# Batch 1's first attention beside batch 0's later layers, and one merged order of events

### What does this kernel compute?

```python
x = x + _L0_attn_ref(_layernorm(x), Wq, Wk, Wv, Wo)              # causal, 16 heads of 16
x = x + _L0_ffn_ref(_layernorm(x), W_up, W_gate, W_down)         # ternary weights, 256 -> 1024 -> 256, silu gate
x = x + _L1_attn_ref(_layernorm(x), w_qkv, b_qkv, w_out, b_out)  # one head of 256, not causal
x = x + _L1_ffn_ref(_layernorm(x), gate_w, gate_b, ...)          # 16 experts of 176, top 4, and a shared one
```

### What was edited?

The functions that list the events are replaced by ten streams (weight preparation, attention without its scores, scores, their transposed form, two kinds of turning, values, later layers, routing, experts) and a string that says from which stream the next event comes. In that string batch 1's first attention lies between the events of batch 0's feed-forward and second attention. No expert event comes before the last product of batch 1's first attention, `wo`. Batch 1's first attention gets tiles of its own, which lie in the memory of the expert weights and activations; so the first raw expert weights are loaded after its last `st`, and the first split of them waits for `wo`. It also uses all four PSUM slots, as batch 0 does, without the slot in which the feed-forward's sum is held. The statistics of the layer norms get a third set, and `zinv` a second one.

```diff
+def attention(b):
+    events = [("x_stats", b), ("pads", b), ("x_norm", b), ("turn", b, 0), ("qk", b, 0), ("qk", b, 1), ("v", b)]
+    return events + [("ering",)] * (b == 1) + [("tz", b), ("wo", b)]
...
+def streams():
...
+    return {
+        "W": preparation(),
+        "A": [e for b in range(B) for e in attention(b)],
+        "S": scores,
+        "X": [("st", b, p, u) for b, p in pairs for u in range(TJ)],
+        "K": [("tkq", b, p) for b, p in pairs],
+        "Q": [("tsq", b, p) for b, p in pairs],
+        "V": [(kind, b, g) for b, g in groups for kind in ("pv", "to")],
+        "L": [e for b in range(B) for e in layers(b)],
+        "R": [(kind, b) for b in range(B) for kind in ("tl", "route", "tp2")],
+        "E": [e for n in range(STEPS) for e in expert_events(n)],
+    }
+MERGE = (
+    "AAAWWAWWAAWWAWWWKKWSSSSSSSKQSXSSXXKSSQXSSXXKSSXSSSSXVSSQQSXSXKXXSKVQSXSSXXSXVSSSXSQXSSXKXXVSXSXQSXVX"
+    "XXSVQXXWXXXVVAWAWLLALAALALLAAAKKSLSSSSKLLQSSSXLLSSXLLQKSXSSXLXSSLLQKSSSXLSSXLXVSXLLSQSSKLLSXLSXLSSS"
+    "SLXKXXLXLQVXQLVSXKVLLXXSSSXLXSSLSSLXXLSXLSLQLLQVXXXLXXXXXAVVLVALAELREEREEELEEERLEEEELLLEEEEELLLEEEEE"
...
 def program_order():
...
+    left = {name: iter(events) for name, events in streams().items()}
+    return [("first_load",)] + [next(left[name]) for name in MERGE]
...
+ATTENTION = ("turn", "qk", "v", "tkq", "tsq", "s", "st", "pv", "to", "tz", "wo")
+def alone(e):
+    if e[0] in ("tern", "cb", "vo"):
+        return True
+    if e[0] in ("logits", "tl", "tp2"):
+        return False
+    return e[1] == 0 or e[1] == 1 and e[0] in ATTENTION and (e[0] != "turn" or e[2] == 0)
...
+                ways = 4 if alone(e) else 2
                 n += 1
+            if n % ways == sums:
+                n += 1
...
+        with ExitStack() as before:
+            sb("kept", [P, 2, KH, T], F32R, before)
+            pt_b = sb("pt_b", [P, 2, PT_AT[TJ]], F32, before)
+            vh_b = sb("vh_b", [P, TJ, NH, 32], F32, before)
+            xn_b = sb("xn_b", [P, TJ, D], F32, before)
+            ot_b = sb("ot_b", [P, T], F32, before)
+            q2_b = sb("q2_b", [P, 2, T], F32R, before)
+            q1_b = sb("q1_b", [P, 2, T], F32R, before)
+            keys_b = sb("keys_b", [P, 4, T], F32R, before)
+        with ExitStack() as before:
+            sb("kept_too", [P, 2, KH, T], F32R, before)
+            xt_b = sb("xt_b", [P, 2, KH, T], F32R, before)
         xe = sb("xe", [P, 2, 2, KH, T], F32R)
         w13 = sb("w13", [P, R13, 8, P], F32R)
...
                 elif kind == "ering":
-                    sp.wait_ge(l_vector, value(VE, ("tern", 2)))
-                    sp.wait_ge(l_psum, value(PE, ("cb",)))
+                    sp.wait_ge(l_psum, value(PE, ("st", 1, NP - 1, TJ - 1)))
                     for n in range(2):
                         load_raw13(n)
                         load_raw2(n)
...
                 elif kind == "w13s":
                     n = e[1]
                     act.wait_ge(raw13_loaded[n % 2], 16 * (n // 2 + 1))
+                    if n == 0:
+                        act.wait_ge(l_psum, value(PE, ("wo", 1)))
...
+                            if n == 0:
+                                for old in LAST_ALONE:
+                                    wait_read(old)
```

More of the change, by code:

```diff
@@ L51, with preparation @@
 PE, SC, VE, GP = range(4)
[L57 to L98, removed]
+def preparation():
+    return [("split0",), ("wsplit", 1), ("abs", 0), ("tern", 0), ("abs", 1), ("wsplit", 2), ("tern", 1), ("wsplit", 3),
+            ("wsplit", 4), ("abs", 2), ("tern", 2), ("vo",), ("cb",)]
@@ L99, in layer_events, with layers @@
+def attention(b):
+    events = [("x_stats", b), ("pads", b), ("x_norm", b), ("turn", b, 0), ("qk", b, 0), ("qk", b, 1), ("v", b)]
+    return events + [("ering",)] * (b == 1) + [("tz", b), ("wo", b)]
+def layers(b):
+    events = [("ln", b, 1), ("turn", b, 1)]
     for m in range(FM + 2):
         if m < FM:
-            add("up", b, m)
+            events.append(("up", b, m))
         if 1 <= m <= FM:
-            add("hl", b, m - 1)
+            events.append(("hl", b, m - 1))
         if m >= 2:
-            add("down", b, m - 2)
@@ L106, in layer_events @@
[L106 to L152, removed]
+            events.append(("down", b, m - 2))
@@ L155, in expert_events @@
+    return events + [("x2", b), ("ln", b, 2), ("bias", b), ("turn", b, 2), ("qk1", b, 0), ("qk1", b, 1), ("v1", b),
+                     ("s1", b, 0), ("s1", b, 1), ("ri", b), ("tp", b, 0), ("tp", b, 1), ("out1", b), ("ln", b, 3),
+                     ("turn", b, 3), ("logits", b)]
 def expert_events(n):
-    out = [("e", n, 0)]
+    out = [("w13s", 0)] if n == 0 else []
+    out.append(("e", n, 0))
     if 2 <= n < CHUNKS + 2:
@@ L166, in expert_events @@
     return out
-BESIDE = {
[18 rows of a table removed]
-def program_order():
[L192 to L198, removed]
+def streams():
+    scores, pairs, groups = [], [(b, p) for b in range(B) for p in range(NP)], [(b, g) for b in range(B) for g in range(NG)]
+    for b, p in pairs:
+        scores += [("s", b, p, u) for u in range(TJ)] + [("aux", b, p)]
+    return {
[12 more added lines that the diff above has]
+    "AAAWWAWWAAWWAWWWKKWSSSSSSSKQSXSSXXKSSQXSSXXKSSXSSSSXVSSQQSXSXKXXSKVQSXSSXXSXVSSSXSQXSSXKXXVSXSXQSXVX"
+    "SXXSVQXXWXXXVVAWAWLLALAALALLAAAKKSLSSSSKLLQSSSXLLSSXLLQKSXSSXLXSSLLQKSSSXLSSXLXVSXLLSQSSKLLSXLSXLSSS"
+    "SLXKXXLXLQVXQLVSXKVLLXXSSSXLXSSLSSLXXLSXLSLQLLQVXXXLXXXXXAVVLVALAELREEREEELEEERLEEEELLLEEEEELLLEEEEE"
+    "LEEELLEEELEELLEEEEEEEELEELEEEEEEELEEEEEEEEEELEEEELLEELELEEELLEEELEELEELEEEELEELLAELEELEEEELEEEEELEEE"
+    "EELLEEELLEEELEEEEELELAEELAARREEAAEEERKKESSESSEEAESSSEESSSEKKEEQQESXESSEESSSEESSEXXEEXXEXXEEKQEXSSEES"
+    "SEESSSEVKESXEXSEXXEQQEKVEXSEXSSESXEXVKESSEXSSEXXEQVEXXESSEXSEXXEVQEXSESXXEQXEXXEVXEXVEVAEEAEEELELELL"
+    "LLELLLLLEALLLELELLLLLELLELLLLELEELLELELLLLLLELLELEEALLAELARREEAAAKKESSESSESERKEQEESSESSSEEXSEXXEKQES"
+    "SEEXSESXSESSEXXEKQEXVSSESSESXEXSSEXXEEKQESXEXXESSEQKVEXSESSSESSEKVXEXSSEXQEXXEQVEXSEXXESSEVXSEXXEQXE"
+    "XXEEXXEVVEVAEAEELEELEELLLLLELLLLELLLELLLLLELLLLLELLELEELLELELLLLLELLLELEELLELEREREREEEEEEEEEEEEEEEEE"
+    "EEEEEEEEEEEEEEEEEEEEEEEEEEEEEEEEEEEEEEEEEEEEEEEEEEEEEEEEEEEE")
+def program_order():
+    left = {name: iter(events) for name, events in streams().items()}
+    return [("first_load",)] + [next(left[name]) for name in MERGE]
 def signals(e):
@@ L255 @@
         "vo": (1, 1), "out1": (0, 4), "logits": (1, 0), "tp2": (1, 0), "cb": (0, 1)}
+ATTENTION = ("turn", "qk", "v", "tkq", "tsq", "s", "st", "pv", "to", "tz", "wo")
[5 more added lines that the diff above has]
+    return e[1] == 0 or e[1] == 1 and e[0] in ATTENTION and (e[0] != "turn" or e[2] == 0)
 def slots():
     slot, held, had = {}, {}, {}
-    n = 0
+    n, sums = 0, None
     for e in ORDER:
[L263 to L273, removed]
-            n += 1
[L275 to L285, removed]
+        if e[0] == "x2":
+            sums = None
+        if e[0] == "down" and e[2] > 0:
+            slot[e] = sums
+        elif e[0] in READ or e[0] in ("down", "tl"):
+            ways = 4 if alone(e) else 2
+            n += 1
+            if n % ways == sums:
+                n += 1
+            slot[e] = n % ways
+            held[e] = had.get(slot[e])
+            had[slot[e]] = e
+            if e[0] == "down":
+                sums = slot[e]
+    return slot, held, [had[i] for i in (2, 3) if i in had]
+SLOT, HELD, LAST_ALONE = slots()
 def program(nc, t, out):
@@ L309, in program @@
             ones = sb("ones", [P, P], F32, early)
+            abssum = sb("abssum", [P, 3], F32, early)
+            tnhalf = sb("tnhalf", [P, 3], F32, early)
+        with ExitStack() as before:
[10 more added lines that the diff above has]
+            xt_b = sb("xt_b", [P, 2, KH, T], F32R, before)
         xe = sb("xe", [P, 2, 2, KH, T], F32R)
@@ L371, in program @@
         ptr = sb("ptr", [P, 2, TJ, T], F32R)
[L373 to L376, removed]
+        stats = sb("stats", [P, 3, TJ, 6])
+        mv = sb("mv", [P, 3, TJ, 2])
+        vareps = sb("vareps", [P, 3, TJ])
+        rstd = sb("rstd", [P, 3, TJ])
         negm = sb("negm", [P, 2, TJ, 2])
-        zinv = sb("zinv", [P, TJ, 4])
+        zinv = sb("zinv", [P, 2, TJ, 4])
         nm1 = sb("nm1", [P, TJ])
@@ L441, in bank_of, with second, statistics_of, pairs_pt @@
             return 2 * SLOT[e]
+        def second(b):
+            return int(b == 1)
+        pt_of, vh_of, xn_of, ot_of, q2_of, q1_of, keys_of, xt_of = ((m, m_b) for m, m_b in (
+            (pt, pt_b), (vh, vh_b), (xn, xn_b), (ot, ot_b), (q2, q2_b), (q1, q1_b), (keys, keys_b), (xt, xt_b)))
         def to_xt(b, n):
-            return xe[:, b % 2] if n == 3 else xt
+            return xe[:, b % 2] if n == 3 else xt_of[second(b)] if n == 0 else xt
+        def statistics_of(e):
+            return 0 if e[0] in ("x_stats", "x_norm") else 2 if e[0] == "wo" or e[0] == "ln" and e[2] == 1 else 1
         def normed(b, n):
```

(95 more changed lines are left out.)

5 lines of the change are left out of this document (1 added, 4 removed), and 18 rows, old and new, of the table BESIDE.

### What did one profiled run look like?

One profiled execution on the slowest core, in us unless ns is written; L12 is line 12 of the kernel. 1 busy time (PEld: TensorE's weight loads), 2 busy tenths in 40 slices (PEclk: granted clock), 3 DMA queues, 4 the chain that ended last, 5 costly groups with the idle time before them and its releaser, 6 DMA issues.

```text
span 972.2 us, 15738 instructions
## 1 busy us (share of the span) xinstructions
PE 889.9 (92%) x5872; PEld 710.3 (73%) x5872; DVE 528.4 (54%) x1002; ACT 447.7 (46%) x773; POOL 441.5 (45%) x500
## 2 busy tenths in 40 slices
PE   5487688799999999999999999999999999979996
PEld 4354566577766788787666888887776888868885
DVE  4874454577543655666643656766453746642332
ACT  5355233255656455444555443444556444424442
POOL 3322151236758593623436363423435453435654
PEclk9789797799999999999999999999999999989999
DMA  7000000055554532446334422435444322467773
GB/s 247 1 2 1 22 20 14 33 144 192 177 175 142 179 120 87 174 113 197 124 113 147 154 74 67 122 90 185 130 131 130 120 86 67 144 190 232 247 238 114
DMA packets 55275, 120.13 MB, mean 124 GB/s; under 512 B 5600, under 2 KB 14560, under 8 KB 55200
## 3 DMA queue, kind: packets, MB, share of 16 engines
q1 hardware_dynamic: 55200, 119.13, 38.9%
HBM read 96.63 MB, written 22.41 MB: 122 GB/s over the span
## 4 chain that ended last, share of the span: by engine, by line
PE 76%; DVE 12%; POOL 5%; ACT 4%; issue 2%; DMA 1%; POOLq 0%; DVEq 0%; SPq 0%; ACTq 0%
PE ps L1354 24%; PE ps L1368 12%; PE ps L1094 11%; PE ps L1238 5%; PE ps L1102 5%; PE ps L1200 4%; PE ps L1186 3%; PE ps L1167 3%; PE ps L1310 2%; DVE negm L788 2%; PE ps L1248 2%; DVE xn L696 2%; PE ps L1116 1%; PE ps L1175 1%; POOL ys L659 1%
## 5 line engine op out<-in xcount | busy, mean ns | idle before, releaser
L1354 PE MATMUL ps<-xe,w 128*128 128x512 f32 x1152 | 300.3, 402 | 1.1 <-DVE gx L919 0.7
L1354 PEld LDWEIGHTS ps<-xe,w 128*128 128x128 f32 x1152 | 207.2, 189 | 50.5 <-issue 4.7
L659 POOL TENSOR_TENSOR ys<-rx,ys 128x512 fp32r<-128x512 f32 x96 | 124.0, 1292 | 151.3 <-ACT ys L1071 151.0
L1368 PE MATMUL ps<-w,ys 128*128 128x256 f32 x1152 | 159.9, 289 | 9.1 <-DMA w<-w_split 4.7
L1368 PEld LDWEIGHTS ps<-w,ys 128*128 128x128 f32 x1152 | 148.9, 193 | 18.0 <-issue 6.3
L788 DVE TENSOR_REDUCE negm<-ps 128x2 f32<-128x256 f32 (+3 forms) x128 | 102.8, 820 | 79.2 <-PE ps L1175 78.7
L617 POOL TENSOR_SCALAR_AFFINE_SELECT pt<-pt 128x256 f32<-128x256 f32 x128 | 54.6, 431 | 157.7 <-ACT pt L998 156.7
L666 POOL TENSOR_TENSOR rx<-gx,routing 128x512 f32<-128x512 f32 x88 | 114.3, 1299 | 24.2 <-POOL ys L659 14.0
L998 ACT ACTIVATE pt<-ps 128x1024 f32<-128x1024 f32 (+3 forms) x128 | 87.5, 707 | 77.4 <-PE ps L1186 77.4
L907 DVE SCALAR_TENSOR_TENSOR rx<-tx,rx 128x512 f32<-128x512 f32 x88 | 64.8, 737 | 97.7 <-POOL rx L666 84.9
L1064 ACT ACTIVATE hx<-ps 128x512 f32<-128x512 f32 x88 | 52.3, 594 | 74.8 <-PE ps L1354 74.7
(11 more groups left out here) (155 smaller groups left out, 1249.6 us busy)
## 6 DMA issues: line engine op xcount, KB each, us to landing
w<-w_split SPq DMA_DIRECT2D x72, 512.0 KB, 4.4
routing<-routing_kept SPq DMA_DIRECT2D x88, 256.0 KB
w<-w_split SPq DMA_DIRECT2D x72, 256.0 KB, 3.6
w_split<-w SPq DMA_DIRECT2D x24, 512.0 KB, 4.3
raw<-w_in SPq DMA_DIRECT2D x24, 256.0 KB, 3.3
w_split<-w SPq DMA_DIRECT2D x24, 256.0 KB, 3.9
raw<-w_in SPq DMA_DIRECT2D x24, 128.0 KB, 3.6
xin<-x_in SPq DMA_DIRECT2D x4, 512.0 KB, 3.9
```

Of the source, the lines that this page charges most:

```text
L659: pool.tensor_tensor(ys[:, n % 2, 1], rx[:], ys[:, n % 2, 0].bitcast(F32), ALU.subtract)\
L1354: mm = pe.matmul(ps[:, (U_BANK, G_BANK)[k]], w13[:, n % R13, 4 * l + 2 * k + kh], xe[:, b % 2, q, kh], start=i == 0, stop=i == len(terms) - 1)
L1368: mm = pe.matmul(by_tokens(SUM_BANK + j // 2)[:, j % 2], ys[:, n % 2, l, P * j:P * (j + 1)], w2[:, n % R2, q], start=c == 0 and i == 0 and ...
```

### How long did it take before?

| | |
|---|---|
| time, median of 3 | 972.99 us |
| time of the profiled execution | 973.89 us |
| its span in the trace | 972.2 us |
| TensorE matmul busy | 889.9 us (92%) |
| VectorE busy | 528.4 us (54%) |
| ScalarE busy | 447.7 us (46%) |
| GpSimd busy | 441.5 us (45%) |
| mean granted TensorE clock | 0.965 |
| TensorE's share of the chain that ended last | 76% |

### What happened to the run time?

Run time went down by 4.1%.

The changed kernel takes 932.62 us (median of 4 runs, 932.48 to 934.57) where the kernel before takes 973.12 us: a ratio of 0.9587, 95% interval 0.9570 to 0.9603, so 40 us or 4.1% less. The profiled execution took 934.57 us, with a span of 932.0 us.

The account below looks back on a forecast made before the run. Dependences bound batch 0's later layers, TensorE's summed work 225 to 850 us. From 973 us, minus 32 lost time filled, plus 10 for density and 2 for the experts' seam gives 953; the re-ordered start makes it 951, range 936 to 967.

Parts of the forecast that it names:

- The main cause: Batch 0's feed-forward and second attention, 102 to 188 us: batch 1's first attention fills lost time, gaining at most 32 us.
- the start: Batch 0's first attention: re-ordering, with ternary work moved out of the way of the first scores, lowers 953 to 951 us.
- The merged stretch: Batch 0's later layers with batch 1's first attention: 54 + 66 = 120 us of work, taking 130 us.
- 92% density: In the merged stretch TensorE is less dense than after 225 us; this costs 10 of the 32 us.
- the attention's 66: Batch 1's first attention: 56.0 us in five main groups, estimated 66 us of TensorE with projections and output turning.
- the late load of the experts' first weights: Start of the experts: first raw weights land only after the attention's last score use of that memory, costing 2 us.
- What the experts' part gives back: Full part beside the experts, where TensorE's work sets the end: the attention's estimated 66 us move out.
- The later stretches: From batch 1's routing logits on: the forecast sum has no term for any change there.
- The rival in the forecast: Merged stretch: streams wait for each other, 86 plus 75.00 us against 66 saved, ending at 984 us; slower had chance 0.11.

### Why was the prediction right in direction and too small?

**The main cause, and that was forecast.** Batch 0's later layers, run alone, kept TensorE waiting on chains through the other engines, at a mean granted clock of 0.82; the change puts batch 1's first attention into those waits and takes it out of a stretch beside the experts in which TensorE was busy for 207.5 of 214.5 us. Measured: the stretch with those layers grows by 39.7 us (86.4 to 126.1), the one that the attention left shrinks by 62.8 us (214.5 to 151.7), and the balance is 23 us of the 40 that the change gains. With the attention kept in its new memory, ahead of the experts, but run after those layers instead of between them, the kernel took 969.5 us, within half a per cent of the time before. So the interleaving is what gains, and not the move out of the experts' part.

**The step that failed most: the start.** The forecast gave the re-ordered first attention of batch 0 two microseconds, for one piece of weight preparation moved out of the way, and looked no further at what the new string does to scores, transposed scores and turnings. Measured, that attention ends 10.2 us earlier (its output product starts at 93.3 us instead of 103.5): 8 us that the sum lacked. With the old order of it put back and everything else as changed the kernel took 947.5 us, 14.6 us more by the ratios and 11.5 by the spans of the traces. The named piece was not the main part: with that preparation put back early the kernel took 937.1 us, some 4 more, but the output product came only 1.6 us later, and the rest of the 4 isn't explained. The place of another event counts for more. In the old order each pair's turning of queries (their transposition on TensorE) stands two tiles of scores behind the maxima that it needs, so that VectorE (two maxima, 2.10 us) and TensorE (turnings, values, next scores) take turns; there 126 products take 13.3 us, and at the rate of the new order they take 11.5. With that one turning moved two tiles later in the old order the kernel took 943.0 us instead of 947.5, and the output product came 5.3 us earlier, though only 1.1 us of that lie in the loop where it was read (57 to 78 us). A shorter lag between scores and transposed scores, 6 tiles for 10, gained nothing (949.2 us). So the order of the start is shown to be worth the 10 us, and the place of one turning about half of them; how that place acts outside the loop, and which places give the other half, stays open. The trace of the kernel before showed the loop: VectorE's maxima are the largest entry of its chain up to 104 us (16.8%).

**The merged stretch: work too large, density nearly right.** The forecast took 54 us of full-speed work for the layers and 66 for the attention, 120 us in all, at 92% density, plus 2 us until the experts start: 132 us. The stretch is 126.1 us. TensorE is busy for 116.0 of them, 5.5 at half clock (101.7 to 108.4 us), so it holds about 113 us of full-speed work, 90% of its time. The density was a judgement and not worked out from rows, so that it came so near is partly luck. The mis-sized term is the attention's 66. It began with the rows of the attention's five main groups beside the experts, which add up to 56.0 us, but products of different groups overlap in the trace: in the window of these rows (205 to 420 us of the kernel before) all rows of TensorE add up to 233.6 us where it was busy for 207.3. When each moment of the merged stretch is counted once, for the product that began first, the attention has about 58 us and the layers 58, some 56 of them at full speed. Run by itself, the whole attention kept TensorE busy for 62.5 us at a mean clock of 0.96. Nor did the late load of the experts' first weights open a gap: the last output products end at 216.9 us, the routing products follow, and the first expert product starts at 219.4. Together with the work this term was 6 us too high.

**What the experts' part gives back.** The same 66 us were forecast to leave the stretch beside the experts. That stretch, with the same 516 expert products in it, became 62.8 us shorter: 3 us less than forecast.

**The later stretches, which the forecast put at nothing.** From batch 1's routing logits on the work is the same, but the new string lists those events anew too, and the time fell from 567.8 to 560.9 us, 7 us. In the last stretch, the experts of batch 3 alone, the mean clock was 1.00 where it was 0.96. Three other runs with the new order took 560.7 to 562.8 us for this part, and one with the old order (the kernel before with extra products ahead of this part) 565.0. So some of the 7 us comes with the order and some differs from one execution to the next; no run separates them.

8 + 6 - 3 + 7 = 18 us, which is the distance from 951 us to the measured 933.

**The rival in the forecast**, that both streams would run one after the other in 86 + 75 = 161 us, was priced well for what it describes: run one after the other, they took 160.2 us. Its two terms were off by 5 and 4 us in opposite ways (81.0 and 79.2 us), so that the sum fits is luck in part. It didn't happen: in the merged order TensorE is idle for only 10.1 of 126.1 us.

**How much of it is the clock.** In the kernel before, extra products in the waits of batch 0's later layers raised the mean granted clock there from 0.82 to 0.96 and shortened them from 86.4 to 81.3 us, and the kernel to 967.4 us. So the clock by itself, held up in this way, is worth some 5 of the 23 us; that the rest is filled waiting time is the difference and not a measurement of its own. The records give TensorE's clock as one of two levels, 1.2 or 2.4 GHz, with nothing between, and the low one follows stretches such as that around the second turning of batch 0's later layers (142.0 to 150.7 us), where TensorE was busy for 2.59 of 8.70 us: from 145.5 to 155.6 us the clock is 0.50 throughout. The Trainium skill says the same in "TensorE: Matmul & The Clock Gate", Part 1: the gate has a half and a full setting, and it is activity that opens it; these traces agree.

### What carries over to other kernels?

Where one engine bounds most of a kernel and a stage ahead of it is bound by a chain, the gain from moving independent work into that stage is at most the stage's lost time, and that can be read before the change: span less busy time times clock (some 32 us here, of which the move gained 23). Size the work that moves by TensorE's busy time in a window, not by adding the rows of groups, which overlap (233.6 us of rows in 207.3 us here). But merge, don't only move: with the same work run next to the stage instead of inside it the kernel took 969.5 us, hardly less than before. And when a change rewrites an engine order, follow the chain through every stretch whose order changes, not only the one that the change is named for: the start and the later stretches gave 17 of the 40 us.

### What was not expected of the hardware?

One VectorE operation on 128x2048 elements (two operands in SBUF) took 2.35 us for one weight and 5.40 us for another, in the same kernel and form. From the changed kernel's timelines of VectorE and GpSimd:

```profile
18.95 2.35 DVE L731 SCALAR_TENSOR_TENSOR tup<-stage,thalf,below 128x2048 fp32r<-128x2048 f32 x1
...
30.95 5.40 DVE L731 SCALAR_TENSOR_TENSOR tgate<-stage,thalf,below 128x2048 fp32r<-128x2048 f32 x1
```

```profile
30.10 4.10 POOL L592 TENSOR_TENSOR wq<-stage,wq 128x1536 fp32r<-128x1536 f32 x1 [17.07 <-ACT wq L917]
34.16 3.31 POOL L592 TENSOR_TENSOR wo1s<-stage,wo1s 128x512 fp32r<-128x512 f32 x1
```

The slow one starts while GpSimd's 4.10 us subtraction runs, and ends at 36.35 us, 2.2 us after that one's end at 34.20, about its own length; GpSimd's next, a third as large, then takes 3.31 us. It looks as if one waited for the other rather than both ran slower. The Trainium skill states this in "SBUF — State Buffer", Who interferes with whom: a VectorE instruction with two SBUF inputs contends with a GpSimd instruction that reads SBUF, over a port pair that is held as an exclusive lock. The trace agrees, by 3.0 us here, on the path to the first scores.
